# A graph layer on one core: other order of the weight steps, other one-hots, normalisation in pieces

## The chip, the cores and the metric

The kernel runs on one core of a Trainium2 chip. The metric is the device time of one execution in microseconds (us), as the median of several runs. Before the change it is 191.84 us, the median of 3 runs from 191.70 to 192.15.

## The reference, cut to what matters

Input `x` is 128 nodes by 768 features, in fp32. There are 4096 edges as two lists of indices, `src` and `dst`.

```python
xn = layernorm(x)
# gnn: two graph attention layers; the first has 8 heads, the second has one
h = xn @ W1                       # 768 x (8*768), one block of 768 columns for each head
e = leaky_relu(alpha_s[src] + alpha_d[dst]);  alpha = softmax of e over the edges into dst
y = elu(sum over edges of h[src] * alpha + b1)
gnn = the same once more with W2 (6144 x 768), a_src2, a_dst2, b2, without elu
# mix: linear attention with 12 heads of 64
q, k, v = xn @ qkv_w.T + qkv_b
q_p, k_p = relu(q or k @ proj_mat.T / 16) + 0.001        # 256 features
out = (q_p (k_p.T v)) / (q_p sum(k_p));  mix = out @ proj_w.T + proj_b
x = x + gnn + mix
x = x + gelu(layernorm(x) @ in_weight.T + in_bias) @ out_weight
```

## The kernel before, in words

Nearly all of the time goes into the products with the large weights (47 MB of fp32 read once). They are cut into 120 **steps** (`STEPS`, L37): one step multiplies a 128 x 768 slab of a weight matrix by a 128 x 128 stationary block and adds into one of two PSUM banks `acc`. Steps are in groups (`GROUPS`, L35): 6 steps for each of 8 heads of W1, 6 each for queries, keys and values, 48 for the second graph layer, 6 for the output projection. `QKV_AFTER` (L34) says how many heads stand ahead of the queries: 3 before, so steps 0 to 17 are heads 0 to 2, 18 to 35 are queries, keys and values, 36 to 65 heads 3 to 7, 66 to 113 the second layer and 114 to 119 the output.

A step is done in one of two ways (L661 to L686). A **whole** step is one fp32 product of the slab with the block (`acc<-raw,xT`), and needs no other engine. A **split** step takes the slab apart: ScalarE rounds it to `w_hi` (`split_hi`, L310 to L315), VectorE subtracts to get the rest `w_lo` (`split_lo`, L476 to L480), and TensorE does three fp32r products. `WHOLE` (L52) lists the 22 whole steps; the other 98 are split.

Each engine has its program written out by hand: a loop over the 120 steps, and in iteration i whatever the tables put there. ScalarE does `split_hi` of step i+6 at the end of its iteration i, VectorE `split_lo` of step i+5; there are 7 buffers of each. `HEAD_AT`, `BESIDE_AT` and `TAIL_AT` (L65 to L67) say how many steps behind a group's last one each stage of an attention chain stands: `take` copies the product out of PSUM, `scores` (L510 to L525) does two dot products with the vectors `vecs`, `row` spreads one of them over the partitions by a matmul with the matrix `diag` (L702 to L707), `maximum` (L527), `exponent`, `normalise` (L535), `turn_att` (a transpose), `aggregate` (L713, six matmuls), `add_b1`, `elu_exp` (L369), `elu`, `hidden_hi` and `hidden_lo` (L549). `PAIR_AT` and `PAIR_STARTS` (L79, L80) place the six head pairs of the linear attention in the same way: `pair_features`, `features`, `pair_products`, `keep_att`, `pair_num`, `divide`.

SyncE loads the weights, three steps (1152 KB) at a time, into four buffers `raw` (L248 to L262). Load u waits until the splits and whole steps of load u-4 are done. The vectors of a head (768 KB) stand between loads (L267 to L272) and wait for the scores of the head before.

The start: `x` comes as two halves of 384 columns, one from SyncE's queue and one from ScalarE's; VectorE takes mean and variance (L463 to L449), GpSimd the power -0.5 (`rstd`, L300), VectorE normalises in two halves (L451 to L454), TensorE transposes six blocks (`turn_halves`, L616) behind a stretch of dummy matmuls (`keep_warm`, L624), ScalarE copies them to `xT`, `xT_hi`, and VectorE makes `xT_lo`. GpSimd's program (L284 to L305) is strictly in order. The edges are counted with one-hot rows: 64 tiles of 128 x 128 in bf16, each a comparison of `column` with one index for each partition, 48 by VectorE (`hot_rows`, L456 to L461) and 16 by GpSimd (L298, L302). TensorE multiplies them in 32 matmuls behind step `COUNT_AT` (L688 to L694). `counts` (L487 to L508) also makes `pick` and `row_parts`, with which the biases of queries, keys, values and output are added as a first product of their groups (`open_group`, L644 to L657).

```python
WHOLE = (0, 1, 2, 3, 4, 7, 8, 9, 10, 12, 13, 15, 18, 22, 24, 28, 30, 36, 48, 58, 64, 65)
for c in range(SRC_BEFORE_RSTD):
    nc.gpsimd.tensor_scalar(hot[:, 0, c, :], column[:, :], endf[:, 0, c:c + 1], None, ALU.is_equal)
pool.wait_ge(var_ready, 1)
nc.gpsimd.tensor_tensor(rstd[:, :], vpe[:, :], minus_half[:, :], ALU.pow).then_inc(rstd_ready, 1)
```

Of the kernel before, what the change touches and what calls it, by code (L numbers as in the profile page):

```python
# [5 lines left out]
ALU = mybir.AluOpType  # L6
ACT = mybir.ActivationFunctionType
F32 = mybir.dt.float32
# [25 lines left out]
QKV_AFTER = 3  # L34
# [17 lines left out]
WHOLE = (0, 1, 2, 3, 4, 7, 8, 9, 10, 12, 13, 15, 18, 22, 24, 28, 30, 36, 48, 58, 64, 65)  # L52
# [12 lines left out]
HEAD_AT = dict(zip(STAGES, (1, 2, 6, 6, 6, 7, 7, 8, 10, 9, 11, 12, 13, 14, 16, 19)))  # L65
# [28 lines left out]
def build_gps_layer(nc, x, src, dst, w1, w2, qkv, proj, vectors, b1, rows, pm, w_in, b_in, w_out, out):  # L94
    ctx = ExitStack()
    with ctx:  # L96
# [27 lines left out]
        qk = sb("qk", [P, D])  # L124
        count = sb("count", [P, P])
# [19 lines left out]
        endf = sb("endf", [P, 2, EC])  # L145
# [7 lines left out]
        minus_half, eps, top, ntop, den, dene, rden = (columns[:, k:k + 1] for k in range(7))  # L153
# [8 lines left out]
        hot = scratch[:, 0:2 * EC * P // 2].bitcast(BF16).rearrange("p (a c n) -> p a c n", a=2, c=EC)  # L162
# [38 lines left out]
        diag_ready, row_psum, score_ready = sem("diag_ready"), sem("row_psum"), sem("score_ready")  # L201
# [3 lines left out]
        agg_psum, y_ready, neg_ready, elu_exp_ready = sem("agg_psum"), sem("y_ready"), sem("neg_ready"), sem("elu_exp_ready")  # L205
# [37 lines left out]
        def _(sp):  # L243
            sp.dma_start(x_sb[:, 0:HALF], x[:, 0:HALF]).then_inc(x_landed, 16)
# [3 lines left out]
            for u in range(LOADS):  # L248
# [9 lines left out]
                if u:  # L258
# [583 lines left out]
```

## Time and profile before

| what | value |
|---|---|
| median of 3 runs | 191.84 us |
| the profiled execution, its own time | 191.82 us |
| its span in the trace | 190.1 us |
| TensorE busy (matmul) | 180.6 us, 95% |
| VectorE busy | 159.2 us, 84% |
| ScalarE busy | 135.2 us, 71% |
| GpSimd busy | 14.6 us, 8% |
| moved by DMA | 55.75 MB, mean 293 GB/s |

Busy times are unions of the instructions' spans; a span of VectorE overlaps the next by some 0.09 us, so the pace of an instruction is read from start to start.

### The profile page before, as it was taken

The page shows a single profiled execution, that of the slowest core. Times are in us where ns is not written, and L with a number is a line of the kernel's source. Part 1 is how long each engine was busy: PE and PEld are TensorE (multiplying, and loading weights), DVE is VectorE, ACT ScalarE, POOL GpSimd, SP SyncE. Part 2 cuts the span into 40 slices and gives each one's busy share as a digit, 9 for nine tenths or more (in the row PEclk, how much of TensorE's full clock was granted, in tenths as well). Part 3 has the DMA queues.
Part 4 walks back from the last instruction along what each step waited for, and adds up shares of the span by engine and source line. Part 5 has one row for each costly group of instructions (what it writes and reads, how often), then busy time and mean ns, then how long its engine had stood idle before and what let it go on. Part 6 is the DMA issues. An engine that isn't in the chain of part 4 may idle for free.

```text
span 190.1 us, 3035 instructions
## 1 busy us (share of the span) xinstructions
PE 180.6 (95%) x1057; PEld 160.6 (84%) x1057; DVE 159.2 (84%) x326; ACT 135.2 (71%) x241; POOL 14.6 (8%) x29
## 2 busy tenths in 40 slices
PE   4899999999999999999999999999999999999963
PEld 5757587878889889899897898889998999999741
DVE  1499979969877999999999999999999679988422
ACT  3061536799999964989999998896985497862420
POOL 3699000000000000000000000000000000000010
PEclk9999999999999999999999999999999999999997
DMA  6999999999889999999898878996889986900002
GB/s 192 369 421 357 386 406 400 340 391 335 254 257 311 301 406 414 351 353 367 320 346 328 296 278 268 393 292 219 333 292 409 332 300 234 394 3 0 0 0 83
DMA packets 18802, 55.75 MB, mean 293 GB/s; under 512 B 1450, under 2 KB 2218, under 8 KB 18788
## 3 DMA queue, kind: packets, MB, share of 16 engines
q1 hardware_dynamic: 18356, 55.34, 80.2%
q10 hardware_dynamic: 432, 0.23, 0.4%
q8 instruction: 8, 0.13, 0.3%
q14 instruction: 6, 0.05, 0.1%
HBM read 55.17 MB, written 0.39 MB: 292 GB/s over the span
## 4 chain that ended last, share of the span: by engine, by line
issue 85%; POOL 7%; DMA 3%; PE 2%; DVE 1%; ACT 0%; ACTq 0%; POOLq 0%
POOL scratch L302 6%; DMA ends<-in_dst_dram 3%; PE acc L798 1%; PE small L793 1%; POOLq L96 0%; POOL scratch L298 0%; DVE yt L605 0%; POOL rstd L300 0%; PE wk L621 0%; DVE hf L453 0%; ACT et L430 0%; ACTq L318 0%; ACTq L317 0%; ACT f_hid L433 0%; POOL endf L295 0%
## 5 line engine op out<-in xcount | busy, mean ns | idle before, releaser
L479 DVE TENSOR_TENSOR w_lo<-raw,w_hi 128x768 fp32r<-128x768 f32 x98 | 88.9, 952 | 4.9 <-ACT w_hi L315 4.8
L315 ACT CAST w_hi<-raw 128x768 fp32r<-128x768 f32 x98 | 78.7, 842 | 15.2 <-DMA raw<-in_w_dram 11.1
L684 PE MATMUL acc<-raw,xT 128*128 128x384 f32 x88 | 30.8, 487 | 0.2 <-ACT xT L325 0.2
L684 PE MATMUL acc<-w_hi,xT_hi 128*128 128x384 f32 x88 | 26.0, 376 | 0.0
L684 PE MATMUL acc<-w_hi,hid_hi 128*128 128x384 f32 x96 | 25.7, 349 | 0.0
L684 PE MATMUL acc<-w_hi,hid_lo 128*128 128x384 f32 x96 | 24.4, 335 | 0.0
L684 PE MATMUL acc<-w_lo,hid_hi 128*128 128x384 f32 x96 | 24.4, 335 | 0.0
L684 PEld LDWEIGHTS acc<-raw,xT 128*128 128x128 f32 x88 | 16.1, 191 | 8.4 <-ACT xT L325 0.4
L684 PE MATMUL acc<-w_hi,xT_lo 128*128 128x384 f32 x88 | 22.5, 335 | 0.0
L684 PE MATMUL acc<-w_lo,xT_hi 128*128 128x384 f32 x88 | 22.4, 336 | 0.0
L513 DVE CUSTOM_DVE_ANT_0 qk<-h,vecs 128x768 f32<-128x768 f32 x18 | 17.1, 952 | 0.8 <-ACT h L336 0.8
L684 PEld LDWEIGHTS acc<-w_hi,hid_hi 128*128 128x128 f32 x96 | 16.4, 189 | 1.3 <-issue 1.0
L684 PEld LDWEIGHTS acc<-w_hi,hid_lo 128*128 128x128 f32 x96 | 17.4, 188 | 0.0
L684 PEld LDWEIGHTS acc<-w_lo,hid_hi 128*128 128x128 f32 x96 | 17.3, 188 | 0.0
L684 PEld LDWEIGHTS acc<-w_hi,xT_hi 128*128 128x128 f32 x88 | 15.1, 190 | 2.6 <-issue 0.7
L684 PEld LDWEIGHTS acc<-w_hi,xT_lo 128*128 128x128 f32 x88 | 15.9, 188 | 0.0
L684 PEld LDWEIGHTS acc<-w_lo,xT_hi 128*128 128x128 f32 x88 | 15.9, 188 | 0.0
L365 ACT ACTIVATE yt<-wk,b_sb 128x128 f32<-128x128 f32 x48 | 13.3, 377 | 0.7 <-PE wk L719 0.7
L305 POOL TENSOR_TENSOR rstd<-vpe,columns 128x1 f32<-128x1 f32 x1 | 0.6, 574 | 161.8 <-DVE vpe L449 161.8
L719 PEld LDWEIGHTS wk<-attT,h 128*128 128x128 f32 x96 | 11.9, 191 | 0.5
L719 PE MATMUL wk<-attT,h 128*128 128x128 f32 x96 | 12.0, 275 | 0.0
L302 POOL TENSOR_SCALAR scratch<-column,endf 128x128 bf16<-128x128 bf16 x15 | 11.1, 758 | 0.0
(103 smaller groups left out, 216.0 us busy)
## 6 DMA issues: line engine op xcount, KB each, us to landing
raw<-in_w_dram SPq DMA_DIRECT2D x31, 1152.0 KB, 7.2
vecs<-in_vectors_dram SPq DMA_DIRECT2D x9, 768.0 KB, 5.8
raw<-in_qkv_dram SPq DMA_DIRECT2D x6, 1152.0 KB, 7.6
raw<-in_proj_dram SPq DMA_DIRECT2D x2, 1152.0 KB, 6.0
raw<-in_w_dram SPq DMA_DIRECT2D x3, 384.0 KB, 4.6
out_dram<-yt SPq DMA_DIRECT2D x2, 192.0 KB, 1.9
x_sb<-in_x_dram ACTq DMA_DIRECT2D x1, 192.0 KB, 3.2
x_sb<-in_x_dram SPq DMA_DIRECT2D x1, 192.0 KB, 3.0
```

What stands on the lines that cost most here:

```text
L302: last = nc.gpsimd.tensor_scalar(hot[:, 0, c, :], column[:, :], endf[:, 0, c:c + 1], None, ALU.is_equal)
L305: nc.gpsimd.tensor_tensor(rstd[:, :], vpe[:, :], minus_half[:, :], ALU.pow).then_inc(rstd_ready, 1)
L315: nc.scalar.copy(w_hi[:, n % PARTS, :], raw_of(s)).then_inc(hi_done, 1)
L365: last = nc.scalar.activation(yt[:, t * P:(t + 1) * P], block(wk, t), ACT.Identity, bias=b1_sb[:, c, t:t + 1], scale=1.0)
L479: nc.vector.tensor_tensor(w_lo[:, n % PARTS, :], raw_of(s), w_hi[:, n % PARTS, :].bitcast(F32), ALU.subtract).then_inc(lo_done, 1)
L513: return nc.vector.tensor_tensor_reduce(out=qk[:, :], in0=h[:, c % 2, :], in1=vecs[:, a, :], scale=1.0, scalar=0.0, op0=ALU.mult, op1=ALU.add,
L684: last = nc.tensor.matmul(bank[:, a, 0:HALF], left, right[:, a * HALF:(a + 1) * HALF], start=opens and k == 0, stop=closes and k == len(pa ...
L719: last = nc.tensor.matmul(block(wk, t), h[:, c % 2, cols], attT[:, :], start=True, stop=True)
L793: last = nc.tensor.matmul(small[0:HID, 0:P], w_in_sb[:, t, :], et[:, t * P:(t + 1) * P], start=(t == 0), stop=(t == TB - 1))
L798: last = nc.tensor.matmul(acc[1 - G_OUT % 2][:, a, 0:HALF], f_hid[:, :], w_out_sb[:, a * HALF:(a + 1) * HALF], start=True, stop=True)
```

## The change

The order of groups becomes head 0, queries, keys, values, heads 1 to 7, second layer, output. There are 12 whole steps in place of 22. The chain of head 0 stands 6 steps later, the six pairs start at steps 27 to 59. The one-hots are made by VectorE alone, 8 tiles in one comparison of two bf16 tensors with the two middle dimensions broadcast, and lie interleaved in pairs; GpSimd makes `pick` ahead of `rstd`. `xn` is normalised, transposed and copied in pieces of 1, 2 and 3 blocks. `x` comes as two halves of 64 partitions. The first 6 steps are loaded one by one. The bias rows are added at the end of their groups. `diag` goes, as the matmul takes the dot product as a broadcast stationary operand; one small operation goes from `maximum` and one from `normalise`; the Relu pass of `elu_exp` goes, with the constant moved into the biases. The output buffer of the dot products is `dump` in place of `qk`. Cut to its core:

```diff
-QKV_AFTER = 3
+QKV_AFTER = 1
...
-WHOLE = (0, 1, 2, 3, 4, 7, 8, 9, 10, 12, 13, 15, 18, 22, 24, 28, 30, 36, 48, 58, 64, 65)
+WHOLE = (0, 1, 2, 3, 4, 27, 33, 38, 43, 48, 53, 58)
...
-HEAD_AT = dict(zip(STAGES, (1, 2, 6, 6, 6, 7, 7, 8, 10, 9, 11, 12, 13, 14, 16, 19)))
+HEAD_AT = dict(zip(STAGES, (1, 8, 12, 12, 12, 13, 13, 14, 16, 15, 17, 18, 19, 20, 22, 25)))
...
-PAIR_STARTS = (41, 53, 65, 71, 78, 92)
+PAIR_STARTS = (27, 33, 41, 47, 53, 59)
...
-SRC_BY_POOL, SRC_BEFORE_RSTD = 16, 1
-HOT_BEFORE_LO, HOT_BEFORE_SPLITS, HOT_REST_AT = 10, 19, 2
-COUNT_AT, COUNTED_AT = 10, 11
-SMALLS_AFTER, VECS_AFTER, FIRST_VECS_AFTER = 3, 4, 2
-ROW_SPLIT_AT = 8
+HOT_RUN, HOT_PAIR, SINGLE_LOADS = 8, 2, 2
+HOT_BEFORE_LO, HOT_BEHIND_LO = 3, 5
+PIECES = ((0, 1), (1, 3), (3, TB))
+COUNT_AT, COUNTED_AT = 4, 9
+SMALLS_AFTER, VECS_AFTER, FIRST_VECS_AFTER = 2, 4, 4
+ROW_SPLIT_AT, LOW_ROWS_AT = 4, 5
...
+        column = sb("column", [P, P, HOT_PAIR], BF16)
+        endf = sb("endf", [P, 2, EC], BF16)
+        hot = scratch[:, 0:2 * EC * P // 2].bitcast(BF16).rearrange("p (a u n c) -> p a u n c", a=2, n=P, c=HOT_PAIR)
...
-            sp.dma_start(x_sb[:, 0:HALF], x[:, 0:HALF]).then_inc(x_landed, 16)
+            sp.dma_start(x_sb[0:P // 2, :], x[0:P // 2, :]).then_inc(x_landed, 16)
+            sp.dma_start(ends[:, 0, :], src).then_inc(edges_landed, 16)
...
-            pool.wait_ge(edges_landed, 32)
-            nc.gpsimd.tensor_copy(endf[:, :, :], ends[:, :, :]).then_inc(endf_ready, 1)
-            pool.wait_ge(endf_ready, 1)
-            for c in range(SRC_BEFORE_RSTD):
-                nc.gpsimd.tensor_scalar(hot[:, 0, c, :], column[:, :], endf[:, 0, c:c + 1], None, ALU.is_equal)
-            pool.wait_ge(var_ready, 1)
-            nc.gpsimd.tensor_tensor(rstd[:, :], vpe[:, :], minus_half[:, :], ALU.pow).then_inc(rstd_ready, 1)
+            nc.gpsimd.memset(row_sb[:, :], 0.0).then_inc(rows_clear, 1)
+            nc.gpsimd.iota(column[:, :, :], [[1, P], [0, HOT_PAIR]], base=0, channel_multiplier=0,
+                           allow_small_or_imprecise_dtypes=True).then_inc(column_ready, 1)
+            pool.wait_ge(ident_ready, 1)
+            for r in range(4):
+                nc.gpsimd.tensor_scalar(pick[:, r, :], ones[:, :], ident[:, r:r + 1], ident[:, LOW + r:LOW + r + 1],
+                                        ALU.mult, ALU.add).then_inc(pick_ready, 1)
...
+            for n in range(2):
+                pool.wait_ge(var_ready, n + 1)
+                nc.gpsimd.tensor_tensor(rstd[:, :], vpe[:, :], minus_half[:, :], ALU.pow).then_inc(rstd_ready, 1)
...
-                nc.scalar.activation(et[:, :], yt[:, :], ACT.Relu, scale=-1.0).then_inc(neg_ready, 1)
-                act.wait_ge(neg_ready, c + 1)
-                nc.scalar.activation(et[:, :], et[:, :], ACT.Exp, scale=-1.0).then_inc(elu_exp_ready, 1)
+                nc.scalar.activation(et[:, :], yt[:, :], ACT.Exp, bias=minus_one[:, 0:1], scale=1.0).then_inc(elu_exp_ready, 1)
...
+            def hot_run(n):
+
+                a, r = n // (EC // HOT_RUN), n % (EC // HOT_RUN)
+                pairs = HOT_RUN // HOT_PAIR
+                like = [P, pairs, P, HOT_PAIR]
+                ends_of_run = endf[:, a, r * HOT_RUN:(r + 1) * HOT_RUN].rearrange("p (u c) -> p u c", c=HOT_PAIR)
+                nc.vector.tensor_tensor(hot[:, a, r * pairs:(r + 1) * pairs, :, :], column[:, :, :].unsqueeze(1).broadcast_to(like),
+                                        ends_of_run.unsqueeze(2).broadcast_to(like), ALU.is_equal).then_inc(hot_ready, 1)
...
+            dve.wait_ge(edges_landed, 32)
+            nc.vector.tensor_copy(endf[:, :, :], ends[:, :, :]).then_inc(endf_ready, 1)
+            dve.wait_ge(endf_ready, 1)
+            dve.wait_ge(column_ready, 1)
+            for n in range(HOT_BEFORE_LO):
+                hot_run(n)
...
+            for n in range(HOT_BEFORE_LO, HOT_BEFORE_LO + HOT_BEHIND_LO):
+                hot_run(n)
...
+            def low_rows():
                 dve.wait_ge(small_landed, 16 * SMALLS)
...
-                    for s in range(STEPS_PER_LOAD):
-                        sp.dma_start(raw[:, 0, s, :], weight_view(0)[:, s, :]).then_inc(first_landed[s], 16)
+                    for s in range(u * STEPS_PER_LOAD, (u + 1) * STEPS_PER_LOAD):
+                        sp.dma_start(raw_of(s), weight_view(u)[:, s % STEPS_PER_LOAD, :]).then_inc(first_landed[s], 16)
...
+            def add_rows(g, bank):
+
+                pe.wait_ge(pick_ready, 5)
+                pe.wait_ge(row_parts_ready, 1)
...
-                link(dot(0))
-                nc.vector.tensor_scalar(diag[:, :], ident[:, :], alpha[:, 0:1], None, ALU.mult).then_inc(diag_ready, 1)
+                dot(0).then_inc(source_ready, 1)
+                dve.wait_ge(source_ready, c + 1)
                 dot(1).then_inc(alpha_ready, 1)
...
+            for k, (t0, t1) in enumerate(PIECES):
+                pe.wait_ge(xn_ready, k + 1)
+                for t in range(t0, t1):
+                    to = small[:, 0:P] if k == 0 else wk[:, k - 1, (t - t0) * P:(t - t0 + 1) * P]
+                    last = nc.tensor.transpose(to, xn[:, t * P:(t + 1) * P], ident[:, :])
+                last.then_inc(xT_psum, 1)
...
+                if rows_close:
+                    last = add_rows(g, bank)
...
+                    last = nc.tensor.matmul(small[:, 0:P], hot[:, 1, u, :, k], hot[:, 0, u, :, k],
...
+                nc.tensor.matmul(plane[:, 0:P], alpha[:, 0:1].broadcast_to([P, P]), ident[:, :],
+                                 start=True, stop=True).then_inc(row_psum, 1)
```

## Rows read from the trace of the kernel before

**Rows 1.** Busy time by stage: microseconds busy and (instructions) of each engine

```profile
9.78:23.58 13.80, 13.80 (x49) 8.94 (x50) 13.21 (x53) 5.71 (x8) 9.37 (x13) 1.00 1.03 387
...
44.70:75.90 31.20, 31.20 (x182) 28.26 (x182) 27.26 (x42) 26.76 (x49) 0.00 (x0) 1.00 0.93 324
75.90:133.80 57.90, 57.60 (x364) 52.48 (x363) 56.50 (x114) 52.80 (x106) 0.00 (x0) 1.00 0.89 317
133.80:153.30 19.50, 19.50 (x120) 18.70 (x118) 17.14 (x24) 14.13 (x21) 0.00 (x0) 1.00 0.94 349
```

The columns are the stretch and its length, then PE, PEld, DVE, ACT and POOL, the granted clock, the DMA share and GB/s.

**Rows 2.** Timeline of TensorE: start, length, instruction, idle time before it

```profile
38.27 0.51 PE L684 MATMUL acc<-w_hi,xT_hi 128*128 128x384 f32 x2
...
39.31 0.51 PE L684 MATMUL acc<-w_hi,xT_hi 128*128 128x384 f32 x2
...
40.84 0.33 PE L711 MATMUL plane<-ident,att 128*128 128x128 f32 x1 [0.33 <-ACT att L352]
41.01 1.46 PE L684 MATMUL acc<-raw,xT 128*128 128x384 f32 x4
42.30 1.50 PE L719 MATMUL wk<-attT,h 128*128 128x128 f32 x12
```

**Rows 3.** Groups of instructions by line: busy, mean ns of one | idle before

```profile
L479 DVE TENSOR_TENSOR w_lo<-raw,w_hi 128x768 fp32r<-128x768 f32 x98 | 88.9, 952 | 4.9 <-ACT w_hi L315 4.8
L315 ACT CAST w_hi<-raw 128x768 fp32r<-128x768 f32 x98 | 78.7, 842 | 15.2 <-DMA raw<-in_w_dram 11.1 <-PE acc L684 2.7 <-DMA raw<-in_qkv_dram 1.0
L684 PE MATMUL acc<-raw,xT 128*128 128x384 f32 x88 | 30.8, 487 | 0.2 <-ACT xT L325 0.2
...
L560 DVE TENSOR_SCALAR scratch<-wk 128x1024 f32<-128x1024 f32 x6 | 7.3, 1224 | 0.3 <-PE wk L729 0.3
...
L729 PE MATMUL wk<-scratch,pm_sb 64*128 64x256 f32 x48 | 6.8, 402 | 0.0
...
L743 PE MATMUL small<-scratch 128*128 128x128 f32 x48 | 6.3, 275 | 0.0
...
L752 PE MATMUL small<-scratch,pair_att 128*128 128x65 f32 x24 | 3.3, 261 | 0.0
```

**Rows 4.** Timeline of the start, all engines

```profile
0.88 0.24 POOL L284 IOTA column<- 128x128 bf16 x1 [0.39 <-POOLq L835]
...
1.27 0.74 POOL L289 MEMSET row_sb<- 128x768 f32 x1
...
3.85 0.56 DVE L464 BATCH_NORM_STATS2 stats<-x_sb 128x6 f32<-128x384 f32 x1 [3.85 <-DMA x_sb<-in_x_dram]
...
5.15 0.15 DVE L449 TENSOR_SCALAR vpe<-mv 128x1 f32<-128x1 f32 x1
...
6.88 0.62 POOL L298 TENSOR_SCALAR scratch<-column,endf 128x128 bf16<-128x128 bf16 x1
7.47 0.57 POOL L300 TENSOR_TENSOR rstd<-vpe,columns 128x1 f32<-128x1 f32 x1
...
8.08 0.92 DVE L453 TENSOR_SCALAR hf<-x_sb,mv,rstd 128x384 f32<-128x384 f32 x2 [2.77 <-POOL rstd L300]
...
9.78 6.72 PE L684 MATMUL acc<-raw,xT 128*128 128x384 f32 x20 [0.18 <-ACT xT L325]
```

**Rows 5.** Groups by line again: short elementwise operations of VectorE

```profile
L460 DVE TENSOR_SCALAR scratch<-column,endf 128x128 bf16<-128x128 bf16 x48 | 8.5, 268 | 0.0
...
L524 DVE TENSOR_SCALAR diag<-ident,alpha 128x128 f32<-128x128 f32 x9 | 2.6, 287 | 0.3
...
L494 DVE TENSOR_SCALAR pm_sb<-pm_sb 128x256 f32<-128x256 f32 x1 | 0.3, 287 | 0.0
```

**Rows 6.** Timeline of TensorE: the count of the edges

```profile
23.58 1.95 PE L692 MATMUL small<-scratch 128*128 128x128 bf16 x32
25.34 0.59 PE L684 MATMUL acc<-w_hi,xT_hi 128*128 128x384 f32 x2
```

**Rows 7.** Who waited for whom: total, times, longest

```profile
DVE score L537 <- ACT expo L348: 3.1, 3, 1.8
```

More of the change, by code:

```diff
@@ L152, in build_gps_layer @@
         columns = sb("columns", [P, 8])
-        minus_half, eps, top, ntop, den, dene, rden = (columns[:, k:k + 1] for k in range(7))
+        minus_half, eps, ntop, den, rden, minus_one = (columns[:, k:k + 1] for k in range(6))
         mrec = sb("mrec", [P, 2])
@@ L322, in _ @@
             nc.scalar.activation(expo[:, 0:1], ident[:, 0:1], ACT.Exp)
-            for a in range(2):
-                act.wait_ge(xT_psum, a + 1)
-                nc.scalar.copy(xT[:, 3 * a:3 * a + 3, :].rearrange("p t n -> p (t n)"), wk[:, a, 0:HALF]).then_inc(xT_f_ready, 1)
-            nc.scalar.copy(halves(xT_hi[:, :, :].rearrange("p t n -> p (t n)")), blocks(wk)).then_inc(xT_hi_ready, 1)
+            for k, (t0, t1) in enumerate(PIECES):
+                act.wait_ge(xT_psum, k + 1)
+                piece = small[:, 0:P] if k == 0 else wk[:, k - 1, 0:(t1 - t0) * P]
+                nc.scalar.copy(xT[:, t0:t1, :].rearrange("p t n -> p (t n)"), piece).then_inc(xT_f_ready, 1)
+            act.wait_ge(xT_f_ready, len(PIECES))
+            nc.scalar.copy(xT_hi[:, :, :], xT[:, :, :]).then_inc(xT_hi_ready, 1)
             for s in range(LEAD_HI):
@@ L444, in link, with norm @@
                 dve.wait_ge(dve_chain, chain[0])
-            def norm(tile, to, n, ready):
+            def norm(tile, to, n, ready, pieces):
                 link(nc.vector.bn_aggr(mv[:, :], stats[:, :, :]))
@@ L450, in norm @@
                 dve.wait_ge(rstd_ready, n)
-                for a in range(2):
-                    cols = slice(a * HALF, (a + 1) * HALF)
+                for t0, t1 in pieces:
+                    cols = slice(t0 * P, t1 * P)
                     nc.vector.tensor_scalar(to[:, cols], tile[:, cols], mv[:, 0:1], rstd[:, 0:1],
                                             ALU.subtract, ALU.mult).then_inc(ready, 1)
-            def hot_rows(first, end):
-                for n in range(first, end):
-                    a, c = (1, n) if n < EC else (0, SRC_BY_POOL + n - EC)
-                    last = nc.vector.tensor_scalar(hot[:, a, c, :], column[:, :], endf[:, a, c:c + 1], None, ALU.is_equal)
-                last.then_inc(hot_dst_ready, 1)
@@ L491, in counts @@
                 nc.vector.tensor_scalar(absent[:, :], absent[:, :], FAR, None, ALU.mult).then_inc(count_ready, 1)
+                nc.vector.tensor_scalar(b1_sb[:, :, :], b1_sb[:, :, :], 1.0, None, ALU.add).then_inc(bias_ready, 1)
+                nc.vector.tensor_scalar(pm_sb[:, :], pm_sb[:, :], float(MF) ** -0.5, None, ALU.mult)
+                dve.wait_ge(count_ready, 1)
+            def low_rows():
                 dve.wait_ge(small_landed, 16 * SMALLS)
-                nc.vector.tensor_scalar(pm_sb[:, :], pm_sb[:, :], float(MF) ** -0.5, None, ALU.mult)
-                dve.wait_ge(ident_ready, 1)
-                for r in range(4):
-                    last = nc.vector.tensor_scalar(pick[:, r, :], ones[:, :], ident[:, r:r + 1], ident[:, LOW + r:LOW + r + 1],
-                                                   ALU.mult, ALU.add)
-                link(last)
                 dve.wait_ge(row_hi_ready, 1)
@@ L572, in _ @@
             for i in range(len(STEPS)):
-                if i == HOT_REST_AT:
-                    hot_rows(HOT_BEFORE_SPLITS, 2 * EC - SRC_BY_POOL)
+                if i == LOW_ROWS_AT:
+                    low_rows()
                 if i == COUNTED_AT:
@@ L626, in keep_warm @@
                 for _ in range(n):
-                    nc.tensor.matmul(small[:, 0:P], ident[:, :], ones[:, :], start=True, stop=True)
+                    nc.tensor.matmul(plane[:, 0:P], ident[:, :], ones[:, :], start=True, stop=True)
             pe.wait_ge(const_ready, 4)
@@ L651, in open_group @@
                         pe.wait_ge(qkv_ready, GROUPS[g - 2][1] + 1)
-                rows_of = {G_Q: 0, G_K: 1, G_V: 2, G_OUT: 3}
-                if g in rows_of:
-                    pe.wait_ge(pick_ready, 1)
-                    for a in range(2):
-                        nc.tensor.matmul(bank[:, a, 0:HALF], pick[:, rows_of[g], :],
-                                         row_parts[:, a * HALF:(a + 1) * HALF], start=True, stop=False)
+                if g == G_OUT:
+                    add_rows(g, bank)
+            def add_rows(g, bank):
+                pe.wait_ge(pick_ready, 5)
+                pe.wait_ge(row_parts_ready, 1)
+                for a in range(2):
+                    last = nc.tensor.matmul(bank[:, a, 0:HALF], pick[:, {G_Q: 0, G_K: 1, G_V: 2, G_OUT: 3}[g], :],
+                                            row_parts[:, a * HALF:(a + 1) * HALF], start=(g == G_OUT), stop=(g != G_OUT))
+                return last
             def step(s):
```

110 lines of the change are left out of this document (44 added, 66 removed).

## The prediction

> **What bounds the kernel now.** I read the busy times by stage first. From the first weight step to the last, TensorE has work in every slice: 13.8 of 13.8 us, 31.2 of 31.2, 57.6 of 57.9, 19.5 of 19.5 [rows 1]. So the end is the start of the steps, plus TensorE's own work, plus its few waits, plus a tail that the change leaves as it is. VectorE comes close behind: in the third of these stretches it is busy 56.5 of 57.9 us [rows 1], and still TensorE waits only 0.3 us there. DMA moves 387 GB/s in the first stretch and 317 to 349 in the later ones [rows 1]; a step's 393 KB take 1.02 us at the first rate. Next comes TensorE's timeline. A split step lasts from 38.27 to 39.31, 1.04 us; a whole step from 41.01 to 42.30, 1.29 us [rows 2]. A whole step is thus the dearer one on TensorE by 0.25 us, and the cheaper one for VectorE by a split (88.9 / 98 = 0.91 us) and for ScalarE by 78.7 / 98 = 0.80 us [rows 3]. The group of 88 records is 22 whole steps of 4 [rows 3]. Last the start: the variance is there at 5.15 + 0.15 = 5.3 us, but GpSimd, held by the edges' landing, does a one-hot tile (0.62 us) first and the power at 7.47 (0.57 us), so that VectorE normalises at 8.08 and step 0 begins at 9.78 [rows 4].
>
> **The change, part by part.**
>
> Twelve whole steps in place of 22: TensorE does 10 x 0.25 = 2.5 us less, all of it on the path. The price is ten more splits, 9.1 us for VectorE and 8.0 for ScalarE, which have to fit beside TensorE.
>
> Start. GpSimd no longer waits for edges ahead of the power, but makes the five `pick` tiles there. In its order: small memsets from 0.88, identity, the 0.74 us memset, the iota with twice the elements (0.24 us before), ending at about 2.6. A pick tile is a tensor_scalar like the one-hot of 0.62 us [rows 4]; five take 3.1, or 3.8 if they stretch by a fifth, so GpSimd is free at 5.7 to 6.4. The variance, now behind both halves of x before its first step, I put 0.15 us later, at about 5.45. The power then ends at 6.3 to 7.0, I take 6.65, against 8.04: 1.4 us earlier. From there to step 0 it was 9.78 - 8.08 = 1.70 us [rows 4]. In pieces, only the last three transposes stand behind the normalisation, and the copy of block 0 is long done: about 1.5. Step 0 begins near 8.25 in place of 9.78: 1.5 us saved, between 1.0 and 2.0. The first slabs hide below that: x has landed by 3.85, slabs come every 1.02 us and whole steps take one every 1.29.
>
> x comes as two halves of 64 partitions. The trace shows only halves of 128 partitions, of which the first has landed by 3.85 [rows 4]. The Trainium skill (SBUF — State Buffer, "Door 1: The DMA port swizzle") says that partitions 0 to 63 reach only 8 of 16 ports, 196 GB/s at 1 MiB. By it each half would take an estimated 1.0 us, 0.5 more than at full rate, and speak against this edit. No run here shows it. My sum is without it: GpSimd's tiles, not the variance, are last at that point.
>
> One-hots. They took VectorE 8.5 us for 48 tiles [rows 5] and GpSimd the other 16. Now VectorE makes 64 in 8 comparisons of 1024 elements. No bf16 tensor_tensor is in the trace. Slow end: the fp32 subtraction's 952 ns for 768 elements [rows 3], at one element for each 1.04 ns 1.22 us, paced at 1.13: 9.0 us. Fast end: `pm_sb` takes 287 ns for 256 elements and `diag` the same for 128 [rows 5], so some operations here pass two elements in 1.04 ns; at that rate 1024 elements take about 0.68, paced at 0.60: 4.8 us. The row nearest in type is the one-hot itself: 268 ns in bf16 where `diag`, the same form in fp32, takes 287 [rows 5]; 16-bit elements are the faster ones. I take the fast end. VectorE then goes: normalised at 7.75, indices cast, 3 comparisons, `xT_lo`, 5 comparisons, done at 13.9. TensorE ends step 4 at 8.25 + 5 x 1.29 = 14.7 and then counts, so 0.8 us of cover remain; the count itself (25.34 - 23.58 = 1.76 us [rows 6]) covers the first split. If the cover goes, the count waits and every step behind it.
>
> The Trainium skill (VectorE: DVE Perf Modes, "The perf-mode tier table") gives bf16 tensor_tensor two elements a cycle and fp32 one. By it the fast end holds. That no run here shows yet.
>
> The count now reads operands with a stride of two elements. Between no cost and the 0.105 us of an fp32 block of 128 (1.26 us for the twelve records [rows 2], two for each block, at half the bf16 load's speed), 32 times, less the 1.76: 0 to 1.6 us. fp32r slabs stream four bytes an element at full pace already, which this stride resembles: I take 0.
>
> Bias rows at the end instead of the start of three groups: the same matmuls. They wait for `pick` (GpSimd, done by 6.4) and `row_parts` (VectorE's iteration 5, near 20), and step 11 ends near 24: 0, with 4 us of cover. Behind the new wait of `low_rows` stand the splits; it needs small loads that now go out one load earlier. The first vectors go out two loads later, but `scores` of head 0 stands at iteration 13 instead of 7. SyncE's other waits keep their order. 0.
>
> Chains: `diag` (287 ns [rows 5]) and two one-element operations fewer for each of nine chains, about 0.5 us for VectorE each; one Relu pass less for ScalarE. Nothing on TensorE's path, but this pays for part of the splits.
>
> Order and pairs. The same matmuls are issued, elsewhere. The six pairs now lie all ahead of the second layer. Does VectorE keep up? Take steps 24 to 83, before from 44.7 to 133.8: 89.1 us, VectorE busy 27.3 + 56.5 = 83.8 [rows 1]. After: one split more (0.9), one pair more (7.3 / 6 = 1.2 [rows 3] and 0.3), two heads' scores and softmax more (each two passes of 768 elements and four short ones, 2.9), one `elu` and one `hidden_lo` more (1.8), `ao_lo` (0.9), less 5 x 0.5: 92.2 us. TensorE: 89.1, one pair (1.13 + 1.05 + 0.55 = 2.7 [rows 3]), two heads' attention (aggregate 1.5 [rows 2] and 0.5), transposes 0.6, less two bias products and two turns (1.9) and one whole step: 94.3. VectorE is loaded 98%, as in the stretch from 75.9 before, where TensorE lost 0.3 us. It comes in with a lead of up to five steps. 0 for the sum.
>
> The wait of 0.33 us for `att` at 40.84 [rows 2] stood behind head 1's softmax, where VectorE waited up to 1.8 us for the exponential [rows 7]. Head 1 now has other work around it; I take the wait as gone, 0.3.
>
> **Sum.** 190.1 - 2.5 - 1.5 - 0.3 = 185.8 us of span. The profiled execution has 191.82 - 190.1 = 1.72 around its span, and stands 0.02 below the median: 187.5 us.
>
> **Rivals.**
>
> (a) Slow one-hots: 8 comparisons at 1.13, done at 18.1 instead of 14.7. The count and all behind it start 3.4 us later: 190.9. For it: the nearest tensor_tensor is fp32, and two inputs are broadcast. Against: the 16-bit rows. 0.09.
>
> (b) The start does not move, because pick tiles stretch to over 1 us beside DMA and the power ends at 8: 187.5 + 1.5 = 189.0. Against: 0.62 us for the like tile. 0.07.
>
> (c) DMA bounds the long run of the second layer, now without pairs between. It must bring 393 KB every 1.04 us, 378 GB/s. If it gives only the 349 of the stretch from 133.8 [rows 1], a step takes 1.13, and some 42 steps lose 3.5 us: 191.0. Against: 387 GB/s in the first stretch. 0.05.
>
> (d) Slower than before: VectorE's in-order waits. With it loaded 98% over 60 steps, a wait for ScalarE's exponential cannot be made good. If each of seven heads waits the 1.8 us of the longest [rows 7], that is 12.6 us; slack is 94.3 - 92.2 = 2.1 and the lead five steps, 5.2; TensorE loses 5.3: 192.8. It turns the result from 1.7 us of wait for each head. For it: VectorE's load. Against: the like stretch before lost 0.3. 0.09.
>
> The forecast has 0.70; alone its range is 186.4 to 188.6.
>
> **How the numbers follow.** A measurement of this kernel can tell about 0.2% (0.4 us) from no change. Forecast, (a), (b) and (c) lie below 191.4, though a third of (a) and (c) with some further loss would land within it; (d) lies above 192.2, with a part of it within. Faster 0.87, same 0.05, slower 0.08. The range goes from 186.4 (start 2.0 earlier and a little more) to 191.2, which takes in (a), (b) and (c).
>
> **What would show it.** Step 0 begins near 8.3; power ends near 6.7; 48 records for whole steps (12 x 4); eight comparisons of some 0.68 us, the last done before step 4 ends; the count lasts 1.76; TensorE's steps end about 4.3 us earlier, with less than 0.7 us of idle time between them. Wrong if TensorE shows waits for `w_lo` in steps 54 to 83, if the comparisons take 1.2 us, or if ScalarE waits for loads while in the second layer.

## The result, and the profile after

The changed kernel takes **195.76 us** (4 runs, 194.38 to 197.59), the kernel before beside it 191.82 (4 runs): ratio 1.0168, 95% interval 1.0132 to 1.0205. The longest of the four runs is in a slow state, and the ratio and its interval leave it out. The profiled execution took 194.38 with a span of 192.6, so the median lies 1.4 us above the one that the trace explains. The forecast was 187.5. The trace thus has to show 6.9 us that the sum lacks, and the other 1.4 of the median are outside it. TensorE's last step began at 178.43, 2.9 us later than before (175.50), where 4.3 us earlier was forecast.

The start, from the timeline of all engines (beside [rows 4]):

```profile
1.39 0.74 POOL L293 MEMSET row_sb<- 128x768 f32 x1
...
2.08 1.51 POOL L294 IOTA column<- 128x256 bf16 x1
...
3.59 1.73 POOL L298 TENSOR_SCALAR pick<-ones,ident 128x128 fp32r<-128x128 f32 x4
...
5.23 0.56 DVE L467 BATCH_NORM_STATS2 stats<-x_sb 128x6 f32<-128x384 f32 x1 [5.23 <-DMA x_sb<-in_x_dram]
5.43 0.80 POOL L302 TENSOR_SCALAR pick<-pick,ident 128x128 fp32r<-128x128 f32 x1
...
6.53 0.15 DVE L450 TENSOR_SCALAR vpe<-mv 128x1 f32<-128x1 f32 x1
...
6.76 0.57 POOL L306 TENSOR_TENSOR rstd<-vpe,columns 128x1 f32<-128x1 f32 x1 [0.54 <-DVE vpe L450]
7.37 1.06 DVE L454 TENSOR_SCALAR hf<-x_sb,mv,rstd 128x128 f32<-128x128 f32 x3 [0.69 <-POOL rstd L306]
...
8.56 1.90 DVE L463 TENSOR_TENSOR scratch<-column,endf 128x1024 bf16<-128x1024 bf16 x3
...
8.87 1.46 PE L690 MATMUL acc<-raw,xT 128*128 128x384 f32 x4
```

x now lands at 5.23 instead of 3.85, so the variance (there at 6.68), and not GpSimd (free at 6.23), is last at the power. The power ends at 7.33 and step 0 begins at 8.87, 0.9 us earlier than before, where 1.5 was forecast.

The waits of TensorE, summed over the trace (what waited, on what; us in total, times, longest). The lines left out are the start and the last layer, as before:

```profile
PE wk L607 <- ACT qk L406: 2.0, 1, 2.0
...
PE plane L715 <- DVE alpha L509: 1.2, 1, 1.2
PE plane L720 <- ACT att L354: 1.1, 1, 1.1
PE wk L607 <- DVE scratch L560: 1.0, 1, 1.0
PE acc L690 <- DVE w_lo L482: 0.6, 2, 0.4
```

Where before there were two short waits for `att`, 0.33 us [rows 2] and 0.30 at 120.16, there are now two clusters. The first is at 29.63, behind step 13, where the queries are transposed (`turn`); the others lie between 115 and 130, about the end of head 7 and the start of the second layer. With 0.22 us at 22.8 they make 2.00 + 0.22 + 0.95 + 1.19 + 0.42 + 1.11 = 5.9 us. The start makes 0.6. That is 6.5 of the 6.9.

Busy time by stage, columns as in [rows 1]:

```profile
8.87:18.28 9.41, 9.41 (x61) 6.67 (x59) 8.39 (x13) 4.52 (x7) 0.00 (x0) 1.00 1.04 369
18.28:35.01 16.73, 14.50 (x86) 13.86 (x85) 14.46 (x23) 13.40 (x19) 0.00 (x0) 1.00 1.03 403
43.96:141.33 97.37, 93.64 (x579) 84.31 (x578) 86.90 (x155) 79.41 (x157) 0.00 (x0) 1.00 0.82 297
61.00:104.50 43.50, 43.50 (x277) 38.15 (x275) 39.77 (x82) 36.06 (x78) 0.00 (x0) 1.00 0.87 302
104.50:115.64 11.14, 10.19 (x71) 9.83 (x70) 11.00 (x22) 10.09 (x21) 0.00 (x0) 1.00 0.68 268
115.64:134.87 19.23, 16.51 (x103) 15.54 (x102) 16.91 (x30) 16.23 (x34) 0.00 (x0) 1.00 0.77 285
```

In the second line (steps 6 to 17) DMA is busy throughout and delivers 403 GB/s, while TensorE is busy 14.5 of 16.7 us: I read it as bound by supply, and an experiment below moves 768 KB out of it. In the fifth VectorE is busy 11.00 of 11.14 us, in the fourth only 91%. In the sixth all engines have holes: a chain of waits, not a full engine.

The groups that answer to [rows 3] and [rows 5]:

```profile
L482 DVE TENSOR_TENSOR w_lo<-raw,w_hi 128x768 fp32r<-128x768 f32 x108 | 98.7, 952 | 10.2 <-ACT w_hi L316 10.0
L316 ACT CAST w_hi<-raw 128x768 fp32r<-128x768 f32 x108 | 85.7, 845 | 14.8 <-DMA raw<-in_w_dram 7.0 <-DMA raw<-in_qkv_dram 6.4 <-DMA raw<-in_proj_dram 1.5
...
L690 PE MATMUL acc<-raw,xT 128*128 128x384 f32 x48 | 17.0, 490 | 0.0
...
L463 DVE TENSOR_TENSOR scratch<-column,endf 128x1024 bf16<-128x1024 bf16 x8 | 5.0, 686 | 0.0
```

The two clusters, each on the engine that was late. ScalarE between 15 and 29 us:

```profile
15.44 2.31 ACT L316 CAST w_hi<-raw 128x768 fp32r<-128x768 f32 x3 [2.74 <-DMA raw<-in_qkv_dram]
18.98 0.84 ACT L316 CAST w_hi<-raw 128x768 fp32r<-128x768 f32 x1 [1.23 <-DMA raw<-in_qkv_dram]
...
27.32 1.57 ACT L316 CAST w_hi<-raw 128x768 fp32r<-128x768 f32 x2 [2.40 <-DMA raw<-in_qkv_dram]
28.79 0.79 ACT L406 COPY qk<-acc 128x768 f32<-128x768 f32 x1
```

ScalarE's program is in order: the copy of the queries (`qk<-acc`) stands behind a split whose slab has not come, although the queries are finished: their last step is 11, and TensorE is through with step 13. TensorE's transposes stand behind that copy. A late load thus stops TensorE by way of a copy that needs nothing from the load.

VectorE between 114 and 125 us:

```profile
114.67 0.29 DVE L560 TENSOR_TENSOR scratch<-small,mrec 128x128 f32<-128x128 f32 x1
114.88 0.95 DVE L482 TENSOR_TENSOR w_lo<-raw,w_hi 128x768 fp32r<-128x768 f32 x1
...
116.07 0.16 DVE L533 RECIPROCAL columns<-columns 128x1 f32<-128x1 f32 x1
118.42 0.96 DVE L582 TENSOR_TENSOR ao_lo<-wk,ao_hi 128x768 fp32r<-128x768 f32 x1 [2.18 <-ACT ao_hi L422]
...
122.76 0.95 DVE L509 CUSTOM_DVE_ANT_0 dump<-h,vecs 128x768 f32<-128x768 f32 x1
...
124.64 1.82 DVE L482 TENSOR_TENSOR w_lo<-raw,w_hi 128x768 fp32r<-128x768 f32 x2
```

Behind the last divide VectorE must wait for TensorE to transpose the result and for ScalarE to round it (`ao_hi`): 2.18 us idle, beside head 7's chain. TensorE was done with the transposes at 115.02 + 0.87 = 115.89, before VectorE's idle time began. What filled it was ScalarE's own program ahead of the rounding:

```profile
115.72 0.98 ACT L377 ACTIVATE et<-yt,columns 128x768 f32<-128x768 f32 x1
116.56 0.43 ACT L354 ACTIVATE att<-score,columns 128x128 f32<-128x128 f32 x1
116.85 0.83 ACT L338 COPY h<-acc 128x768 f32<-128x768 f32 x1
117.53 0.85 ACT L422 CAST ao_hi<-wk 128x768 fp32r<-128x768 f32 x1
```

Everything behind VectorE's idle time (split, `hid_lo`, `elu`, the dot products `alpha`) is late by that, and TensorE waits at 123.78 for alpha and at 125.74 for `w_lo`.

### The profile page after: what moved, and what is told of

It is laid out like the page before. It is cut to its first block, busy times and chain, and to the rows that moved or that the text cites. A ratio compares the mean times of both kernels' runs of the same rounds, so it can differ in the third digit from the quotient of the medians.

```text
span 192.6 us, 3017 instructions
## 1 busy us (share of the span) xinstructions
PE 178.7 (93%) x1077; PEld 162.8 (85%) x1077; DVE 159.6 (83%) x267; ACT 137.1 (71%) x244; POOL 6.6 (3%) x18
## 4 chain that ended last, share of the span: by engine, by line
issue 92%; DMA 2%; PE 2%; DVE 1%; ACT 0%; POOLq 0%; POOL 0%
DMA x_sb<-in_x_dram 2%; PE acc L807 1%; PE small L802 1%; POOLq L97 0%; POOL rstd L306 0%; DVE stats L467 0%; DVE yt L599 0%; PE wk L615 0%; DVE hf L454 0%; ACT et L431 0%; DVE stats L468 0%; ACT f_hid L434 0%; DVE mv L449 0%; DVE vpe L450 0%
## 5 line engine op out<-in xcount | busy, mean ns | idle before, releaser
L482 DVE TENSOR_TENSOR w_lo<-raw,w_hi 128x768 fp32r<-128x768 f32 x108 | 98.7, 952 | 10.2 <-ACT w_hi L316 10.0
L316 ACT CAST w_hi<-raw 128x768 fp32r<-128x768 f32 x108 | 85.7, 845 | 14.8 <-DMA raw<-in_w_dram 7.0
L690 PE MATMUL acc<-w_hi,xT_hi 128*128 128x384 f32 x108 | 30.6, 364 | 0.2 <-DVE w_lo L482 0.2
L690 PE MATMUL acc<-w_lo,xT_hi 128*128 128x384 f32 x108 | 27.6, 336 | 0.0
L690 PE MATMUL acc<-w_hi,xT_lo 128*128 128x384 f32 x108 | 27.6, 336 | 0.0
L509 DVE CUSTOM_DVE_ANT_0 dump<-h,vecs 128x768 f32<-128x768 f32 x18 | 17.2, 955 | 0.3
L690 PE MATMUL acc<-raw,xT 128*128 128x384 f32 x48 | 17.0, 490 | 0.0
L690 PEld LDWEIGHTS acc<-raw,xT 128*128 128x128 f32 x48 | 8.7, 190 | 4.6 <-issue 0.3
L381 ACT ACTIVATE hid_hi<-hf,columns 128x768 fp32r<-128x768 f32 x8 | 7.5, 943 | 2.1 <-DVE hf L540 2.0
L621 PE MATMUL plane<-ones,ident 128*128 128x128 f32 x48 | 7.4, 323 | 1.6 <-POOL ident L291 1.6
```

Of the source, the lines that this page charges most:

```text
L316: nc.scalar.copy(w_hi[:, n % PARTS, :], raw_of(s)).then_inc(hi_done, 1)
L381: nc.scalar.activation(hid_hi[:, c * TB:(c + 1) * TB, :].rearrange("p t n -> p (t n)"), hf[:, :], ACT.Identity, bias=minus_one[:, 0:1], sc ...
L482: nc.vector.tensor_tensor(w_lo[:, n % PARTS, :], raw_of(s), w_hi[:, n % PARTS, :].bitcast(F32), ALU.subtract).then_inc(lo_done, 1)
L509: return nc.vector.tensor_tensor_reduce(out=dump[:, :], in0=h[:, c % 2, :], in1=vecs[:, a, :], scale=1.0, scalar=0.0, op0=ALU.mult, op1=AL ...
L621: nc.tensor.matmul(plane[:, 0:P], ident[:, :], ones[:, :], start=True, stop=True)
L690: last = nc.tensor.matmul(bank[:, a, 0:HALF], left, right[:, a * HALF:(a + 1) * HALF], start=opens and k == 0, stop=closes and k == len(pa ...
```

## The experiments

Thirteen kernels ran, the first eleven to part the causes, the last two on the question that was then open. The changed kernel's median lies 1.4 us above its trace, so differences from it are given by the spans of the traces too. Ratios are to the kernel before on the same chip; unless said otherwise a kernel is the changed one with one edit.

**x in column halves.** `x[0:P // 2, :]` and its partner become `x[:, 0:HALF]` and `x[:, HALF:D]`.

> The changed kernel with one edit undone: x comes again as two halves of 384 columns on all 128 partitions. In the changed kernel x had landed by 5.23 us instead of 3.85, and step 0 began at 8.87 instead of the 8.25 forecast. Theory that the halves of 64 partitions are slow: mean and variance begin near 4.2, the power then waits for the pick tiles (done at 6.23) and ends near 6.8, step 0 begins near 8.35, 0.5 us earlier; the time falls by 0.5 us if the weights are there in time for it, and by less if the wait of 2.0 us at step 13 (supply of weights) takes it back. Rival, that x is late because of the edges' transfer and the six single loads behind it: x lands near 5.2 again and nothing moves.

195.61 us (6 runs), ratio 1.0122 (1.0054 to 1.0190); span 191.9 for 192.6. x landed at 4.15, step 0 began at 8.29 against the forecast 8.25. Over all kernels, the eight versions of the changed kernel with halves of 64 partitions had x between 4.77 and 5.28, the six with column halves between 3.97 and 4.15. The start is explained; the rest of the loss is not there.

**ao_lo later.**

```diff
-AO_TURN, AO_HI, AO_LO = (PAIR_STARTS[-1] + k for k in (6, 7, 6))
+AO_TURN, AO_HI, AO_LO = (PAIR_STARTS[-1] + k for k in (6, 7, 8))
```

> The changed kernel with VectorE's part of the output's split (ao_lo) two iterations later, at 67 in place of 65, behind ScalarE's part at 66. Theory that VectorE's wait of 2.2 us for ao_hi, in the middle of its fully loaded stretch, is what later makes TensorE wait 1.2 us for a dot product, 0.4 for w_lo and 1.1 for att in steps 66 to 77: these go, and the time falls by about 2.7 us. Rival, that VectorE's load alone is too much there: the wait goes, the work behind it stays late, and TensorE's waits in steps 66 to 83 still sum to 2 us or more; the time falls by under 1 us.

195.32 us (6 runs), ratio 1.0140 (1.0085 to 1.0196). VectorE's idle time went, but TensorE then stood 2.38 us in front of the aggregation, whose output shares the PSUM buffer `wk` with the transposes that `ao_lo` had yet to read:

```profile
122.78 1.62 PE L728 MATMUL wk<-attT,h 128*128 128x128 f32 x6 [2.38 <-DVE ao_lo L582]
```

I took this as a defeat of the theory that this operation was the cause, and held the load of VectorE for it. That reading was too quick, as the last experiments show: the wait had only changed its owner. The trace has a second reason. Behind that idle time the granted clock stood at 0.50, which is 1.2 GHz, from 122.7 to 126.1 (in the changed kernel's trace it was 1.00 there), and twelve aggregation matmuls took 2.90 us in place of 1.50. Half of 3.4 us is 1.7, so this run can't price the edit.

**Pairs where they were.** `PAIR_STARTS = (41, 53, 65, 71, 78, 92)`; the turn of the result moves with the last pair, from step 65 to 98.

> The changed kernel with the six pairs and the output's transposes where they were before (41, 53, 65, 71, 78, 92). Theory that the load of VectorE and ScalarE in steps 24 to 83 causes the waits of 0.95, 1.2, 0.4 and 1.1 us from step 64 to 77: with two to three pairs fewer there all four go, 3.7 us, and the wait of 2.0 us at step 13 stays; time near 192. Rival, that the order of heads and its waits cause them whatever the pairs: they stay within 1 us of their sum and the time changes by less than 1 us.

191.83 us (12 runs), ratio 0.9995 (0.9956 to 1.0033). After 100 us only two waits of 0.2 us are left in the loop; the wait for the queries stayed, with 2.41 us. So 3.9 us of the median hang on these places, and 2.5 of the span (192.6 to 190.1), but two things moved: the pairs' work and the turn.

**22 whole steps, the list of before.**

> The changed kernel with the 22 whole steps of before. By the ledger of TensorE's work alone the time rises by 2.5 us (ten whole steps more at 0.25). Theory that the splits were bought with waits: the wait of 2.0 us at step 13 goes, since steps 7 to 10 and 12 need no split and take TensorE longer while the weights arrive; the late waits shrink, as steps 64 and 65 need none; the time changes by less than 1 us either way. If it rises by over 2 us the splits cost nothing and the waits have another cause.

194.99 us (6 runs), ratio 1.0158 (1.0098 to 1.0218). The forecast says 2.5 us slower than the changed kernel; by the medians it was not slower at all, by the spans 0.4 (193.0 for 192.6). The wait for the queries fell to 0.9, which fits whole steps that need no rounding and take slabs more slowly.

**First vectors two loads later.** `FIRST_VECS_AFTER = 6` for 4.

> The changed kernel with the first head's vectors (768 KB) sent after load 6 instead of load 4, so that the load for steps 15 to 17 does not share the queues with them. In the changed kernel that load is not there until 27.3 us, ScalarE stands 2.4 us before it and copies the queries late, and TensorE waits 2.0 us at step 13. Theory that the supply of weights sets that wait: 768 KB at 403 GB/s are 1.9 us, ScalarE's wait falls to under 1 us and TensorE's to under 0.5; time 1.5 to 2 us lower, and the late waits stay. Rival, that the load is late for another reason (it is issued late, since its buffer comes free late): the wait stays above 1.5 us.

193.23 us (12 runs, 192.78 to 194.13), ratio 1.0057 (1.0028 to 1.0087). The wait for the queries was gone, the late waits unchanged, and the spread of the runs narrower. ScalarE's wait for the slab fell from 2.40 us to 0.29:

```profile
25.74 1.57 ACT L316 CAST w_hi<-raw 128x768 fp32r<-128x768 f32 x2 [0.29 <-DMA raw<-in_qkv_dram]
```

768 KB at the 403 GB/s of that stretch are 1.95 us, the size of the wait. This shows the supply as the cause of the first cluster. Its price is less clear: the median fell by 2.5 us, the span by only 1.1 (192.6 to 191.5). Of these 0.5 is a start that was earlier (step 0 at 8.40 for 8.87, x at 4.77), and waits for `w_lo` grew by 0.5. With the pairs of before the same number is worth more: the combined kernel below begins its last step at 173.56, the kernel above with the pairs of before at 175.90, and only 0.2 of that is the start.

**The small edits alone.** `QKV_AFTER`, `HEAD_AT`, `PAIR_STARTS`, `WHOLE` and `FIRST_VECS_AFTER` as before; what is left is the start, the one-hots, the bias rows and the shorter chains.

> The small edits alone: the changed kernel with the order of groups, the chain of head 0, the pairs and the 22 whole steps as before, and the first vectors after load 2 as before. Theory that the order with its pairs and splits costs, and the small edits gain: step 0 begins 0.9 to 1.4 us earlier than before, TensorE's work is that of before, waits stay under 1 us; 190.5 to 191.2 us. Rival, that the small edits cost something in themselves (loads one by one, small loads early): 192 us or more.

191.30 us (12 runs), ratio 0.9946 (0.9917 to 0.9975). Step 0 began 1.3 us earlier, at 8.46, yet the last step at 175.44 against 175.50: waits for `att` (1.7 us in two, 1.4 the longest, where before there were 0.6) ate most of the head start.

**Combined.** Late vectors, column halves, pairs of before.

> The changed kernel with the pairs where they were before, x as two halves of columns, and the first vectors after load 6. If the three causes are separate (pairs 3.8 us of late waits, vectors 1.5 to 2 us at step 13, x 0.5 us), the time is 189.5 to 190.2 us, below both kernels. Rival, that the supply of weights in steps 5 to 23 takes back whatever is gained ahead of it: 191 us or more, with TensorE's waits there still at 2 us.

**189.82 us** (6 runs), ratio 0.9849 (0.9797 to 0.9902): faster than both kernels. It has the new order of groups and the twelve whole steps, so neither of these by itself makes a kernel slower than before.

**The turn of queries and keys one step later**, on top of that.

> The kernel before this one (e7) with the transposes of queries and keys one step later in TensorE's program. Theory that at step 13 TensorE stands before the transposes while the next step's w_lo is ready: the wait there falls by one step's 1.0 us, or goes. Rival, that the steps themselves lack their weights then: the wait moves to w_lo and the time is that of e7.

190.35 us (6 runs), ratio 0.9868 (0.9808 to 0.9928): no gain; nothing waited for it any more.

**Three more whole steps (60, 62, 64)**, with late vectors.

> The kernel of e5 (changed kernel, first vectors after load 6), with steps 60, 62 and 64 whole as well: three splits fewer (2.6 us of VectorE) exactly where it falls behind, at 0.25 us each for TensorE. Pairs and order stay. Theory that VectorE's load in iterations 55 to 70 is the cause of the late waits (1.0 + 1.2 + 0.5 + 1.2 us): they fall by 2.5 us or more, and the time by about 1.8 us to 191.4. Rival, that the place of the pairs and of the output's transposes makes these waits whatever the load: they stay and the time rises by 0.75 us to 194.

193.99 us (12 runs), ratio 1.0083 (1.0048 to 1.0118). Three splits fewer for VectorE just ahead of the late cluster did not help; the median rose by 0.76 us, three times the 0.25 of a whole step. In its profiled execution the granted clock stood at 0.51 from 126.7 to 130.1, so later times can't be compared. The wait lies ahead of that, at full clock: VectorE, with less to do, waited longer, 2.68 us for 2.18:

```profile
119.36 0.96 DVE L582 TENSOR_TENSOR ao_lo<-wk,ao_hi 128x768 fp32r<-128x768 f32 x1 [2.68 <-ACT ao_hi L422]
```

An overloaded engine gets better by this, one that waits for another engine's answer doesn't. The wait for the queries was back here with 0.93 us, so late vectors do not end it in every execution.

**22 whole steps on the combined kernel.**

> The kernel of e7 with the 22 whole steps of before. e7 has few waits, so the edit's own price should show: 10 x 0.25 = 2.5 us more of TensorE's work, less the 0.7 us wait for w_lo near step 9 and 0.4 us of waits for features: 191.4 to 192.3 us. If the time rises by under 1 us, the twelve whole steps are worth little even without the late waits.

190.22 us (6 runs), ratio 0.9882 (0.9832 to 0.9932), 0.4 above the combined one. Windows of steps 66 to 71 and 72 to 77, first with 12 whole steps, then with 22:

```profile
102.98:114.36 11.38, 11.08 (x73) 9.87 (x72) 10.98 (x20) 10.13 (x21) 0.00 (x0) 1.00 0.78 290
114.36:124.25 9.89, 9.64 (x63) 9.13 (x62) 9.79 (x18) 7.76 (x18) 0.00 (x0) 1.00 0.95 346
```

```profile
105.09:115.66 10.57, 10.57 (x73) 9.90 (x71) 10.39 (x20) 9.76 (x21) 0.00 (x0) 1.00 0.77 284
115.66:124.86 9.20, 9.20 (x64) 9.16 (x62) 9.10 (x17) 7.95 (x17) 0.00 (x0) 1.00 0.95 360
```

Step 66 comes 2.1 us earlier with 12, of the 2.5 that ten swaps of 0.25 make. Then 1.5 are given back over twelve steps with the same matmuls. The rows show 0.55 as idle; from start to start, all of it lies at two places, where the transpose of `att` and the pair products stand between two steps: 2.06 and 2.00 us there with 12 whole steps, 1.27 and 1.27 with 22. The pair products wait there for VectorE's `scratch`. I take it that VectorE, with more splits behind it, comes into the stretch with less of a lead; it is busy 98% of it in either kernel.

**Pairs spread, two of them early**: late vectors, column halves, starts (27, 33, 41, 53, 65, 80).

> The kernel of e7 with three pairs as in the change (27, 33, 41) and three later (53, 65, 80). In e7 TensorE waits 0.4 us for features in steps 66 to 78, where VectorE has three pairs and two heads. By the load theory these go, since only one pair is left there, and none come earlier, as steps 24 to 44 had slack: 189.2 to 189.7 us. Rival, that a pair for each head from step 27 on is already too much: waits appear in steps 27 to 50 and the time is 190.5 or more.

191.94 us (12 runs), ratio 0.9977 (0.9945 to 1.0009), 2.1 above the combined kernel. Its waits that the other lacks are 1.1 for `att` of head 7 and 0.9 for the last divide, at step 86: 2.0 together.

**The turn alone moved out of the chains.** Late vectors, pairs as in the change, and

```diff
-AO_TURN, AO_HI, AO_LO = (PAIR_STARTS[-1] + k for k in (6, 7, 6))
+AO_TURN, AO_HI, AO_LO = (PAIR_STARTS[-1] + k for k in (39, 40, 39))
```

> As the changed kernel with the first vectors after load 6 (193.23 us), with the turn of the linear attention's result (transposes, ScalarE's copy ao_hi, VectorE's ao_lo) at steps 98, 99, 98, where the kernel before has it, in place of 65, 66, 65. The pairs stay at 27 to 59. Theory of the round trip: VectorE, which runs some steps ahead, has to stop in its iteration 65 for TensorE's transposes and ScalarE's copy (2.1 us), and head 7's chain and the splits behind it are late by that. Then the waits of TensorE for the divide, for alpha and most of that for att go, VectorE does not idle over 1 us in steps 60 to 75, and the time falls by 2 to 3 us, to 190.3 to 191.2. Theory of the load (VectorE has more work than time in steps 24 to 70 wherever this turn stands): only the 0.95 for the divide goes and a wait for att or w_lo of a like size takes its place, 192.6 to 193.2.

190.86 us (11 runs), ratio 0.9903 (0.9867 to 0.9940). The kernel before was unquiet beside it (193.35 over 22 runs, 191.59 to 196.48); against the late vectors alone the drop is 2.4 us by the medians, and 2.3 by the spans (191.5 to 189.2). VectorE and then TensorE of this kernel:

```profile
115.13 0.16 DVE L533 RECIPROCAL columns<-columns 128x1 f32<-128x1 f32 x1
115.21 0.94 DVE L482 TENSOR_TENSOR w_lo<-raw,w_hi 128x768 fp32r<-128x768 f32 x1
...
118.67 0.95 DVE L509 CUSTOM_DVE_ANT_0 dump<-h,vecs 128x768 f32<-128x768 f32 x1
...
120.55 2.69 DVE L482 TENSOR_TENSOR w_lo<-raw,w_hi 128x768 fp32r<-128x768 f32 x3
123.16 0.28 DVE L523 SCALAR_TENSOR_TENSOR expo<-score 128x128 f32<-128x128 f32 x1
```

```profile
126.12 0.33 PE L720 MATMUL plane<-ident,att 128*128 128x128 f32 x1 [1.08 <-ACT att L354]
```

The waits for the divide and for alpha are gone with the same pairs and the same number of splits. This is what the round-trip theory said and the load theory did not, and the time is within its range of 190.3 to 191.2. The wait for `att` stays: the maximum (L523) stands behind three splits in VectorE's program, and ScalarE's exponential behind the maximum.

**The same with column halves.**

> The same with x in two halves of 384 columns. By the start measured before (step 0 at 8.3 to 8.4 in all such variants with late vectors) this edit is worth 0 to 0.5 us here. If the round trip was the cause of the late loss, it comes within 0.5 us of the combined kernel with the pairs of before (189.82); if the pairs cost by their load, it stays 2 us or more above that.

191.36 us (12 runs, 189.89 to 192.11), ratio 0.9920 (0.9879 to 0.9960). Neither expectation was met: its median is 1.5 above the combined kernel's, its span (188.7) 1.0, the size of the wait for `att` (1.1). Whether early pairs cost more than that isn't settled.

## Why the prediction was wrong

**The start.** A term mis-sized by 0.6 us, and the wrong wait last: "GpSimd's tiles, not the variance, are last at that point". GpSimd was free at 6.23, but x came 1.4 us later and took the variance to 6.68. Even 6.23 is luck: the iota ended at 3.59 where 2.6 was forecast, and the five tiles took 2.64 us where 3.1 to 3.8 were. The Trainium skill (SBUF — State Buffer, "Door 1: The DMA port swizzle") has partitions 0 to 63 behind 8 of 16 ports. The trace agrees in direction, and the cost is larger than the 0.5 us estimated from it: 0.9 by the groups of kernels above. The estimate took the two halves side by side; the trace has them issued at 0.78 and 0.80 and landing 0.9 us apart (3.5 and 4.4 us from issue), where halves of columns were 0.3 apart (3.3 and 3.0). The prediction had seen the rule, and left it out because GpSimd would be last. That was argued with the variance at 5.45 and GpSimd free near 6.1; the 0.5 us would have left 0.1 or 0.2 between the two.

**One-hots and the count.** Right: 0.69 us each against 0.68, the last done at 14.41 against 13.9, ahead of the count at 15.32, which took 1.8 us against 1.76. Of the rivals, (a) did not occur; (b) did with 0.6 of its 1.5 us, for another reason: its pick tiles did not stretch.

**The whole steps.** TensorE's work did fall by the 2.5 us: start and waits alone close the sum to 0.4. But as the worth of the edit "-2.5" is mis-sized: on the combined kernel ten swaps gave 0.4 us, on the changed kernel nothing by the medians and 0.4 by the spans. Each swap also costs VectorE 0.87 us, and takes a slab in 1.04 instead of 1.29 us from a DMA that was full. The trace shows what comes back, as waits of TensorE; how it divides between the two prices is not shown.

**Loads and vectors, "0".** The first failed step: it made 2.0 us of wait in the trace. The prediction checked the order of the waits, not the rate: with no whole step in queries, keys and values TensorE wants 378 GB/s for slabs alone, in a stretch that delivers 403, and the vectors stand in the middle. Rival (c), a DMA bound, was right in kind and put into the wrong stage.

**Order and pairs, "0 for the sum".** The second failed step, and the larger. TensorE's work in steps 24 to 83 was well priced: 93.6 us busy against 94.3. But VectorE's was not 92.2 over 94.3; it was busy 86.9 of 97.4. VectorE's work was thus put 5.3 us too high, and the waits came all the same. The average says nothing here: 91% in one stretch, 99% in the next, and then a hole of 2.18 us. The waits of TensorE around it made 3.7 us. The pairs were costed as six equal parcels. Of the turn of their result, which moves with the last pair, the prediction counted the work (0.9 for `ao_lo`, 0.6 for the transposes) and not the wait. Its three stages stand within one step of each other, and the table has ScalarE round (`AO_HI`, 66) one step behind VectorE's use of it (`AO_LO`, 65). At step 65 that ends VectorE's lead beside head 7; at step 98, in the combined kernel, VectorE idles 0.9 us and TensorE waits for nothing. Moving the turn alone took 2.3 us off the span; of the rest, the wait of 1.1 us for `att` stays with the early pairs. The rule that every instruction of a moved step counts was kept for work and not for waits.

**Rival (d)** had the right sign, and the right engines, VectorE waiting for ScalarE; the wait was another: one of 2.18 us, not seven of 1.8. Of the prediction's signs of being wrong two showed: TensorE waited for `w_lo` at 125.74 (step 72, 0.42 us), and ScalarE waited for loads in the second layer (5.5 us in seven), though TensorE's steps had no wait behind 130.21.

**What stays open.** The median of the changed kernel lies 1.4 us above its profiled execution. The mean granted clock was 1.000 in that one and 0.990 or 0.991 in the three longer runs, of which there are no traces. A mean of 0.991 is what two other traced executions have, `ao_lo` later and three more whole steps, and in both it is made of some 3.4 us at 1.2 GHz in place of 2.4. That is 1.7 us of work, near the excess of two of the three runs. With the pairs of before and early vectors, too, the runs fall in two groups: seven at 0.996 or more took 190.96 to 191.87, five at 0.990 or less 193.10 to 194.54. So the excess goes with the clock, and this is argued and not shown. Why the clock fell in some executions is open. Of the changed kernel's versions with the first vectors after load 4, 17 of 34 runs were at 0.991 or less, of those with load 6, 4 of 77; but the kernel before, which has no wait over 0.33 us in its loop, has such runs too, 12 of the 22 beside the last two kernels. The wait of 1.1 us for `att` of head 7 is seen with early pairs and not in the combined kernel; no version with a split fewer ahead of that maximum was tried, and none in which ScalarE rounds the result ahead of its other three operations.

## What to carry to other kernels

With engines in program order, cost a moved step by its waits as much as by its work: ask what each engine must wait for there, and what is queued behind it. A wait moved by two steps may only change its owner; to test a cause, move it away from everything that shares its buffers, and look at the granted clock behind every long wait before you read the time. Work swapped from a full engine onto two nearly full ones is worth what their fullest stretch leaves, not the difference of durations; and where slabs are taken at 378 GB/s of 403, a 768 KB transfer in their midst has a price: 2.0 us of wait here.

## What the runs showed of the hardware

A load split by partitions (2 x 64) landed 0.9 us later on average than the same 384 KB split by columns, in fourteen kernels without exception. A comparison of two bf16 tensors, one broadcast in a middle dimension, took 0.69 us for 1024 elements, where the fp32 subtraction takes 0.95 for 768; this is the tier that the Trainium skill names (VectorE: DVE Perf Modes, "The perf-mode tier table"). GpSimd's iota of 256 bf16 elements, each index twice, took 1.51 us against 0.24 for 128 plain ones [rows 4]: six times for twice the elements, unnoticed here only because x was later still. In the combined kernel x was there, the variance was done at 5.42, and VectorE waited for the power until 6.82. TensorE's granted clock fell to half for 3.4 us right behind an idle time of 2.38 us in one trace, and behind waits of 1.63 and 0.40 us in another; behind 1.19 and 0.42 us, in the changed kernel, it stayed at 1.00.
